# Batch 0's first eight heads scored in fp32 from rows placed SBUF to SBUF

## The diff under test

Query and key columns are ordered so that heads 0 to 7 of a row kind lie on 32 neighbouring partitions. For batch 0's first two groups the unsplit fp32 rows (`c_full`, `e_rot`) are copied from SBUF to SBUF into `first`, twice, at partitions 0 and 32; their products are fp32, of 8 rows (9 with the maximum), alternating between the two strips. Their maxima are transposed and placed unsplit. Heads 8 to 15 of batch 0 are written and read back as before. Every device-memory write is cut in two halves of heads. The second batch's projections and splits move into the steps before group 0's key scores, the linear weight's quantisation ahead of them all. Several late tiles share memory with `first`.

```diff
-ROW_WRITES = 1 + PARTS
+ROW_WRITES = 2 * (1 + PARTS)
+DIRECT = 2
+def is_direct(n):
+    return 0 <= n < DIRECT
...
+        first = sb("first", [P, 2 * FIRST, T])
+        q_first, k_first = first[:, 0:FIRST, :], first[:, FIRST:2 * FIRST, :]
...
# sync
+            def place_first(r, rows, src):
+                sp.dma_start(q_first[r + rows:r + rows + DE, :, :], src[0:32, :]).then_inc(first_placed[r // 32], 16)
+                sp.dma_start(k_first[r + rows:r + rows + DE, :, :], src[64:96, :]).then_inc(first_placed[r // 32], 16)
+            sp.wait_ge(first_ones_set, 1)
+            sp.wait_ge(c_full_ready, 1)
+            place_first(0, 0, c_full)
+            sp.wait_ge(e_rot_ready, 1)
+            place_first(0, DE, e_rot)
+            place_first(32, 0, c_full)
+            place_first(32, DE, e_rot)
...
             write_plain(0, 0)
-            sp.wait_ge(c_written, 16 * ROW_WRITES)
-            sp.wait_ge(e_written, 16 * ROW_WRITES)
-            place_heads(0, 0, HG, quarter_placed)
-            place_heads(0, HG, HALF, half_placed[0])
-            place_heads(0, HALF, H, half_placed[1])
-            write_plain(1, 1)
+            write_rotary(0, 0)
+            sp.wait_ge(c_written, row_writes(0))
+            sp.wait_ge(e_written, row_writes(0))
+            place_heads(0, HALF, HALF + HG, quarter_placed)
+            place_heads(0, HALF + HG, H, half_placed[1])
# tensor, query_scores
+                rows = slice(0, STACK)
+                if is_direct(m):
+                    r = 32 * (s % 2)
+                    rows = slice(r, r + DH)
+                    q, k = q_first, k_first
+                    if m == 0 and s < 2:
+                        pe.wait_ge(first_placed[s], 16 * 4)
...
-                    pe.matmul(bank[:, i * width:(i + 1) * width], q[0:STACK, h, qb * P:(qb + 1) * P],
-                              k[0:STACK, h, 0:width], start=(i == 0), stop=False, skip_group_check=True)
+                    pe.matmul(bank[:, i * width:(i + 1) * width], q[rows, h, qb * P:(qb + 1) * P],
+                              k[rows, h, 0:width], start=(i == 0), stop=False, skip_group_check=True)
# tensor, key_scores
+                rows = slice(0, P)
+                if is_direct(n):
+                    r = 32 * (u % 2)
+                    rows = slice(r, r + DH + 1)
+                    q, k = q_first, k_first
...
-                    mm = pe.matmul(ps_t[:, col:col + T - kb * P], k[:, h, kb * P:(kb + 1) * P],
-                                   q[:, h, kb * P:T], start=True, stop=True, skip_group_check=True)
+                    mm = pe.matmul(ps_t[:, col:col + T - kb * P], k[rows, h, kb * P:(kb + 1) * P],
+                                   q[rows, h, kb * P:T], start=True, stop=True, skip_group_check=True)
# tensor, step
+                        if b == -1 and (g, s) == (2, 5):
+                            pe.wait_ge(bank_taken["projC"], 1)
+                            first_product(1, 0, "projC")
+                        if b == -1 and (g, s) == (2, 7):
+                            pe.wait_ge(bank_taken["v"], 1)
+                            first_product(1, 2, "projR")
# scalar
+            act.wait_ge(bank_ready["projC"], 1)
+            nc.scalar.activation(c_full[:], first_banks[0][0], ACT.Copy).then_inc(c_full_ready, 1)
# vector, step and opening
+                        if (b, g) == (-1, 3) and s in second_at:
+                            second_at[s](1)
...
-            first_parts(0)
-            first_parts(1)
             quantise_linear_weight()
+            nc.vector.memset(k_first[0:64, :, :], 1.0).then_inc(first_ones_set, 1)
+            dve.wait_ge(w_loaded["rotary"], 16 * 4)
+            for part in first_order:
+                part(0)
```

More of the change, by code:

```diff
@@ L54 @@
 HALF = H // 2
-ROW_WRITES = 1 + PARTS
+ROW_WRITES = 2 * (1 + PARTS)
+DIRECT = 2
+FIRST = DIRECT * HG
 HALF_READS = PARTS + 1
@@ L101, in is_later, with row_writes, max_writes @@
     return not isinstance(b, int) or 2 <= b < NB
+def is_direct(n):
+    return 0 <= n < DIRECT
+def row_writes(b):
+    return 16 * (ROW_WRITES * b + ROW_WRITES // 2)
+def max_writes(m):
+    return 16 * (m + min(m, DIRECT))
 def is_group(n):
@@ L171, in sem, with late, late_rows @@
             return ctx.enter_context(nc.semaphore(name))
+        first = sb("first", [P, 2 * FIRST, T])
+        q_first, k_first = first[:, 0:FIRST, :], first[:, FIRST:2 * FIRST, :]
+        first_maxT = [sb(f"first_maxT{i}", [HG * TB, P]) for i in range(DIRECT)]
+        def late(i):
+            return first[:, i, :]
+        def late_rows(i):
+            return first[:, i, :].rearrange("p (t c) -> p t c", t=TB)
         q_stack = [sb(f"q_stack{i}", [P, H, T], BF16) for i in range(2)]
@@ L190, in build @@
         maxT = [sb(f"maxT{i}", [PARTS * HG * TB, P], BF16) for i in range(2)]
-        o_sb = sb("o_sb", [P, T])
+        o_sb = late(0)
         inv_sum = sb("inv_sum", [P, TB, HG, 2])
[L193 to L200, removed]
+        y = first[:, 9, :].rearrange("p (t h d) -> p t h d", t=TB, h=H)
+        yT = late(1)
+        x_res = late_rows(3)
+        r1 = late_rows(4)
+        x1 = late_rows(5)
+        x1b = late_rows(6)
+        r2 = late_rows(7)
+        out_sb = late_rows(8)
         stats = [sb(f"stats{i}", [P, TB, 6]) for i in range(2)]
@@ L216, in build @@
         xq = sb("xq", [P, T])
-        xqT = sb("xqT", [P, T])
+        xqT = late(2)
         ident = sb("ident", [P, P])
@@ L233, in build @@
         w_downT = probs[1][:, 0:3, :]
-        q_rows = nc.dram_tensor("q_rows", (2, PARTS, DH, H * T), BF16).ap()
-        k_rows = nc.dram_tensor("k_rows", (2, PARTS, PARTS, DH, H * T), BF16).ap()
+        q_rows = nc.dram_tensor("q_rows", (2, 2, PARTS, DH, HALF * T), BF16).ap()
+        k_rows = nc.dram_tensor("k_rows", (2, 2, PARTS, PARTS, DH, HALF * T), BF16).ap()
         sq_ps = [ps(f"sq_ps{i}", [P, 2, T]) for i in range(2)]
@@ L244, in build @@
         first_banks = [(sk_ps[0][:], sk_ps[1][:], sq_ps[0][:, 0, :]),
-                       (sq_ps[0][:, 1, :], sq_ps[1][:, 0, :], sq_ps[1][:, 1, :])]
+                       (sk_ps[0][:], sk_ps[1][:], o_ps[:])]
+        first_mT_ps = misc[0:HG * TB, 0:P]
+        c_full = r_sb
         last_yT = [sq_ps[0][:, h, 0:T // 2] for h in range(2)]
@@ L259, in build @@
         ones_set = sem("ones_set")
+        first_ones_set = sem("first_ones_set")
+        c_full_ready = sem("c_full_ready")
+        first_placed = [sem(f"first_placed{i}") for i in range(2)]
         consts_set = sem("consts_set")
@@ L335, in row_view, with q_dst, k_dst @@
             return rows[:, row:row + DE, :].rearrange("i d (h t) -> (d h) i t", t=T)
[L337 to L341, removed]
+        def q_dst(par, two, row):
+            return row_view(q_rows[par, two], row)
+        def k_dst(par, two, row, i):
+            return row_view(k_rows[par, two][:, i], row)
         block = ctx.enter_context(nc.Block())
@@ L357, in _ @@
             sp.dma_start(xT[0][:], xT_dram[0]).then_inc(xT_loaded, 16)
-            sp.dma_start(rotary_sb[:], rotary).then_inc(w_loaded["rotary"], 16)
+            for i in range(4):
+                sp.dma_start(rotary_sb[32 * i:32 * (i + 1), :, :].rearrange("p k t -> p (k t)"),
+                             rotary.rearrange("(s d two h) k t -> s two d h (k t)", s=2, two=2, h=HALF)[i // 2, i % 2]) \
+                  .then_inc(w_loaded["rotary"], 16)
             load_down(2, w_loaded["v"])
@@ L363, in _, with write_rows @@
             sp.dma_start(bias_sb[:], ffn_b.partition_broadcast(P)).then_inc(w_loaded["late"], 16)
[L365 to L369, removed]
+            def write_rows(b, par, parts, row, written):
+                for two in range(1 if b == 0 else 0, 2):
+                    p0 = 32 * two
+                    sp.dma_start(q_dst(par, two, row), parts[p0:p0 + 32, :, :]).then_inc(written, 16)
+                    for i in range(PARTS):
+                        sp.dma_start(k_dst(par, two, row, i), parts[64 + p0:64 + p0 + 32, :, :]) \
+                          .then_inc(written, 16)
             def write_plain(b, par):
@@ L373, in write_plain @@
                 settle(sp, settled)
-                write_rows(par, c_parts[par], 0, c_written)
+                write_rows(b, par, c_parts[par], 0, c_written)
             def write_rotary(b, par):
@@ L378, in write_rotary @@
                 settle(sp, settled)
-                write_rows(par, e_parts[par], DE, e_written)
+                write_rows(b, par, e_parts[par], DE, e_written)
             def place_heads(par, h0, h1, placed):
-                q_src = q_rows[par].rearrange("i d c -> (i d) c")[:, h0 * T:h1 * T]
-                k_src = k_rows[par].rearrange("j i d c -> (j i d) c")[:, h0 * T:h1 * T]
+                half = h0 // HALF
+                c0, c1 = (h0 - HALF * half) * T, (h1 - HALF * half) * T
+                q_src = q_rows[par, half].rearrange("i d c -> (i d) c")[:, c0:c1]
```

(127 more changed lines are left out.)

9 lines of the change are left out of this document (4 added, 5 removed).

## The computation

```python
q_lat = (x @ Wq_down).reshape(b, t, H, L)      # the same for k_lat, v_lat
q_c = einsum('bthl,ld->bhtd', q_lat, Wq_up_c)  # q_e, k_c, k_e, v the same way
q = concatenate([q_c, rope(q_e)], -1); k = concatenate([k_c, rope(k_e)], -1)
scores = where(causal, einsum('bhqd,bhkd->bhqk', q, k) * DH ** -0.5, -inf)
y = softmax(scores) @ v
x = layernorm(x + y @ Wc)
out = layernorm(x + mx_fp6_quantise(x) @ mx_fp6_quantise(weight).T + bias)
```

## Where the time went without the edit

| | |
|---|---|
| time, median of 3 (lowest, highest) | 421.23 us (418.25, 421.7) |
| the profiled execution: time, span | 420.0 us, 418.5 us |
| TensorE busy (matmul) | 369.9 us, 88% |
| VectorE, ScalarE, GpSimd busy | 321.0, 250.1, 226.1 us |
| granted TensorE clock, mean of the span | 0.946 |

### Profiler output for the unedited kernel

One profiled execution on the slowest core, in us unless ns is written; L12 is line 12 of the kernel. 1 busy time (PEld: TensorE's weight loads), 2 busy tenths in 40 slices (PEclk: granted clock), 3 DMA queues, 4 the chain that ended last, 5 costly groups with the idle time before them and its releaser, 6 DMA issues.

```text
span 418.5 us, 8150 instructions
## 1 busy us (share of the span) xinstructions
PE 369.9 (88%) x2869; PEld 192.6 (46%) x2869; DVE 321.0 (77%) x536; ACT 250.1 (60%) x497; POOL 226.1 (54%) x406
## 2 busy tenths in 40 slices
PE   8934998999989999899989998999899999987652
PEld 5612444445544554455445543554455445542322
DVE  3356876667798888978797889788987798768485
ACT  1230066776776778667857786677666676668400
POOL 9700033734477648764776467845786438546313
PEclk9985589999999999999999999999999999999956
DMA  8167437514741375236632754167404710001000
GB/s 239 34 150 204 125 76 183 126 52 109 177 97 53 86 184 129 60 80 133 121 79 68 176 116 103 53 151 152 106 27 116 184 33 28 3 4 51 2 25 25
DMA packets 31704, 40.99 MB, mean 98 GB/s; under 512 B 4128, under 2 KB 28064, under 8 KB 29504
## 3 DMA queue, kind: packets, MB, share of 16 engines
q1 hardware_dynamic: 30832, 39.69, 39.1%
q10 hardware_dynamic: 832, 0.79, 0.8%
HBM read 25.40 MB, written 14.68 MB: 96 GB/s over the span
## 4 chain that ended last, share of the span: by engine, by line
PE 51%; DVE 23%; POOL 7%; issue 6%; DMA 5%; ACT 5%; ACTq 1%; POOLq 0%; SPq 0%; DVEq 0%
PE sq_ps L575 11%; PE o_ps L625 11%; DVE neg_max L897 10%; PE sk_ps L600 10%; PE sq_ps L579 4%; PE misc L517 4%; DMA q_stack<-maxT 3%; POOL r_odd L1275 2%; PE misc L474 2%; PE misc L549 2%; ACT x L758 2%; DVE t_q L1011 1%; POOL r_odd L1271 1%; PE misc L540 1%; DMA k_rows<-e_parts 1%
## 5 line engine op out<-in xcount | busy, mean ns | idle before, releaser
L897 DVE TENSOR_REDUCE neg_max<-sq_ps 128x2 f32<-128x1024 f32 (+2 forms) x192 | 195.1, 1038 | 54.9 <-PE sq_ps L579 53.6
L795 ACT ACTIVATE probs<-sk_ps 128x512 f32<-128x512 f32 x320 | 183.3, 595 | 68.3 <-PE sk_ps L600 64.7
L575 PE MATMUL sq_ps<-k_stack,q_stack 72*128 72x512 bf16 (+3 forms) x512 | 118.9, 313 | 9.4 <-DVE neg_max L897 7.3
L600 PE MATMUL sk_ps<-q_stack,k_stack 128*128 128x512 bf16 (+3 forms) x512 | 116.2, 302 | 7.9 <-ACT probs L795 4.9
L1207 POOL TENSOR_SCALAR_AFFINE_SELECT probs<-probs 128x512 f32<-128x512 f32 x64 | 43.0, 671 | 95.0 <-ACT probs L795 95.0
L625 PE MATMUL o_ps<-probs,v_aug 128*32 128x512 f32 (+3 forms) x1024 | 88.4, 441 | 3.3 <-POOL probs L1220 3.0
L579 PE MATMUL sq_ps<-neg_mask,ident_bf 128*128 128x128 bf16 (+2 forms) x352 | 88.8, 252 | 0.0
L575 PEld LDWEIGHTS sq_ps<-k_stack,q_stack 72*128 72x128 bf16 x512 | 46.9, 100 | 73.6 <-DVE neg_max L897 28.9
L600 PEld LDWEIGHTS sk_ps<-q_stack,k_stack 128*128 128x128 bf16 x512 | 42.5, 98 | 49.5 <-ACT probs L795 19.1
L1157 POOL TENSOR_SCALAR max_parts<-neg_max 128x16 bf16<-128x16 f32 x32 | 6.6, 205 | 61.2 <-DVE neg_max L897 61.2
L579 PEld LDWEIGHTS sq_ps<-neg_mask,ident_bf 128*128 128x128 bf16 x352 | 35.6, 101 | 5.6 <-issue 0.3
(11 more groups left out here) (159 smaller groups left out, 432.2 us busy)
## 6 DMA issues: line engine op xcount, KB each, us to landing
k_stack<-k_rows SPq DMA_DIRECT2D x15, 576.0 KB
q_stack<-q_rows SPq DMA_DIRECT2D x45, 192.0 KB
k_rows<-c_parts SPq DMA_DIRECT2D x24, 192.0 KB, 3.3
k_rows<-e_parts SPq DMA_DIRECT2D x21, 192.0 KB, 3.2
xT<-in_xT_dram SPq DMA_DIRECT2D x8, 256.0 KB, 2.7
x_res<-in_x_dram SPq DMA_DIRECT2D x8, 256.0 KB, 2.9
out_dram<-out_sb SPq DMA_DIRECT2D x7, 256.0 KB, 3.7
probs<-in_downT_dram SPq DMA_DIRECT2D x3, 512.0 KB, 5.9
```

The costliest lines, as they stand in the source:

```text
L575: pe.matmul(bank[:, i * width:(i + 1) * width], q[0:STACK, h, qb * P:(qb + 1) * P], k[0:STACK, h, 0:width], start=(i == 0), stop=False, sk ...
L600: mm = pe.matmul(ps_t[:, col:col + T - kb * P], k[:, h, kb * P:(kb + 1) * P], q[:, h, kb * P:T], start=True, stop=True, skip_group_check=True)
L795: nc.scalar.activation(probs[g % 2][:, s // 2, half:half + T], sk_ps[s % 2][:], ACT.Exp, scale=SCALE).then_inc(exp_ready, 1)
L897: nc.vector.tensor_reduce(dst, src, AX.X, ALU.max, negate=True).then_inc(sq_taken, 1)
```

## A guess before measuring

Only the opening was taken to act: 24.7 + 20 + 1.8 = 46.5 us to the first key scores, then 23 us for groups 0 and 1, group 2 at 69.7 against 70.8; about 1 us gained, 419.5 us, range 413 to 428.

## Timing with the edit

Slower: a run takes 19.1% more time than it did.

The changed kernel takes 500.63 us (median of 4 runs, 496.48 to 501.88); the kernel before took 419.74 us beside it. The ratio is 1.191, with a 95% interval of 1.181 to 1.201: 81 us slower, where a gain of about 1 us was forecast. The profiled execution took 501.41 us, its span is 499.7 us, and the granted clock of the whole span is 0.855.

What follows compares the result with a forecast made beforehand.

Steps and rivals of the forecast that it cites:

- the clock: TensorE in the opening: gaps shrink to some 2 us, so the granted clock was expected to stay at 1.00.
- a fallen clock: During the fp32 scores: a clock falling to 0.50 would cost more than the 7 us of key strips not overlapping; no chance given.
- The start of the scores: Batch 0's first score product: moves 12 us earlier, as eight small SBUF-to-SBUF transfers should land near 24.5 us.
- The query scores: Groups 0 and 1: 5120 fp32 columns cost about 9.1 us a group, 10 with masks, no overlap; two late projections add 1.8.
- The overlap of the key scores: Key scores of groups 0 and 1: strips overlap, four of five key tiles paired, 5.3 us a group against 2.1.
- Behind the opening: From group 2's key scores on, forecast to start at 69.7 us against 70.8: nothing changes.

## Review

### Why the prediction was wrong

**The main cause: the clock.** The forecast said that TensorE's gaps would shrink to some 2 us, and that the granted clock would therefore stay at 1.00 through the fp32 scores; all products were priced at 1.00. Both halves of that step failed. Ahead of the scores the gap grew: from 26 to 38 us TensorE worked for 2.3 of 12 us, and the clock was at 0.50 from 22 us on. And without gaps the clock did not come back: from 38 to 140 us TensorE was busy for 101 of 102 us, and the clock stood at 0.50 (1.2 GHz) all that time. The second half is the one that counts, and the reason is how little of the array's height the new products span: 8 or 9 of its 128 rows, inside a strip of 32. With the same columns and number type over all 128 rows, zeros in the added rows of one operand, and the start unchanged, the clock was back within 4 us of the first product and the kernel took 447.3 us instead of 500.6. With TensorE kept busy by full-height products until the scores, so that they began at 1.00, the clock fell after two 8-row products and the time stayed at 500.2 us. These are single runs, but the 53 us are ten times the spread of the changed kernel's own runs (496.5 to 501.9).

In the two stretches that hold the new products, full height is worth 50 of the 81 us: 48.1 us of query scores shrink to 23.7, and 54.5 us with the key scores to 28.9. This is not exactly the clock's price, since the full-height products give up the overlap of the strips and, at the same clock, are a little shorter (mostly 0.86 or 0.91 us against 1.05 for 512 columns at 1.00). An estimate of that price is half of the two stretches, 51 us, as TensorE worked through them nearly without a gap. Of the 81.2 us of span in all, 1.6 lie ahead of the scores, 68.3 in the two stretches (102.5 us against 34.2 before) and 11.3 behind them. The forecast named a fallen clock in half a sentence, without a time, and left it out of the range. Whether the eight rows themselves count, the strip of 32 or the alternation between two strips stays open: the full-height products changed all of this at once.

The Trainium skill, on the page "TensorE: Matmul & The Clock Gate", section "What's actually happening", says that activity of TensorE, judged by how busy it has been, releases the throttle on its clock. This case's traces agree for the full-height products and disagree for the 8-row ones, where 10.00 busy us of 10.00 went with 0.50; the measurement decides.

**The start of the scores: 24.5 us forecast, 38.2 measured.** So they began 1.6 us later than before the change, not 12 earlier. Three things were missed. This is the timeline of VectorE in the changed kernel (start us, us, engine, line, operation, tiles, idle before it):

```profile
5.53 4.82 DVE L1003 TENSOR_SCALAR mx_scale<-amax 128x4 f32<-128x4 f32 x1
...
11.44 0.94 DVE L1009 TENSOR_SCALAR c_even<-pow 128x128 f32<-128x128 f32 x1
...
13.38 0.29 DVE L1011 TENSOR_TENSOR r_even<-t_q,c_even 128x128 f32<-128x128 f32 x1
...
16.10 3.47 DVE L1162 MEMSET first<- 64x4096 f32 x1 [0.79 <-issue]
19.50 0.62 DVE L948 TENSOR_TENSOR e_cos<-sk_ps,rotary_sb 128x512 f32<-128x512 f32 x1
...
20.82 0.69 DVE L964 TENSOR_TENSOR e_rot<-e_cos,e_sin 128x512 f32<-128x512 f32 x1
```

First, the quantisation of the linear weight, moved ahead of the rows, took 10.1 us instead of 3.8. Its four-element mx_scale took 4.82 us, where before the change it took 0.17 at 31 us, with GpSimd idle; here it ended at 10.35, just as GpSimd's run of memsets of q_stack did (7.17 us from 3.15). The page "GPSIMD Engine Reference" of the Trainium skill, section "1. Specifications", says that GpSimd shares its SBUF interfaces with VectorE, with contention for VectorE instructions in a two-port mode or with two SBUF inputs. The trace agrees as to the contention in these two times, though it does not show the mode of mx_scale, which has one input; it does not agree for two inputs, since r_even<-t_q,c_even took 0.29 us beside a GpSimd memset and 0.29 before the change without one. With the memset of the key tile behind it, the rotated rows were ready at 21.5 us, about 2 us later than before.

Second, the SP queue took 0.63 to 0.69 us to issue each placement, and issued the last of eight at 24.88.

Third, and most, the placement itself: eight transfers of 64 KB, from 19.60 to 38.17 us, are 28 GB/s; eight row writes of 96 KB, issued behind them on the same queue, moved in the same time. While those writes ran, from 28 to 30 us, the engines moved 192 GB/s at a DMA share (mean busy share of the 16 DMA engines) of 0.93; from 22 to 26 and from 32 to 38 us, with placements alone, the share was 0.21 to 0.27. With four transfers instead of eight the scores began at 30.7 us.

On why the share is that low, the Trainium skill's page "DMA: Bandwidth & Descriptors", section "Why a DMA increments its semaphore by 16 and not by 1", says that a transfer uses the largest number of engines, at most 16, that divides the outer dimension of both sides. The destination here is four partitions deep and the source 32, which by that rule gives an estimate of 4 of 16 engines; the trace's share of about a quarter agrees.

**The query scores: 20 us for two groups and 1.8 for two projections forecast, 23.7 measured at a restored clock.** That no strips overlap here was right: a full-height mask follows each product. The kernel with 128-row products took 23.7 us, the first 3 to 4 at half clock. The size was nearly right, for the clock that was assumed. In the changed kernel itself the same stretch took 48.1 us, at 0.50.

**The overlap of the key scores: 5.3 us a group forecast, 16 measured at half clock, which is 8.0 at full.** The forecast had four of five key tiles paired. It took that from the value products, whose strips are of 32 columns, where those of the key scores are of rows. The timeline of TensorE in the changed kernel:

```profile
86.21 2.07 PE L683 MATMUL sk_ps<-first 9*128 9x512 f32 x2
...
89.39 2.08 PE L683 MATMUL sk_ps<-first 9*128 9x384 f32 x6
...
92.37 2.07 PE L683 MATMUL sk_ps<-first 9*128 9x384 f32 x4
94.38 0.38 PE L587 MATMUL misc<-ident,neg_max 128*16 128x128 f32 x1
94.69 2.07 PE L683 MATMUL sk_ps<-first 9*128 9x512 f32 x2
```

The six instructions that share 2.08 us are the second and third of the group's ten tiles, on the two strips, together in the time of one. So strips of rows do overlap, but only 2 of the 4 pairs come about (the other is the sixth and seventh): in the other two a transpose or a projection stands between the tiles. Ten tiles take eight turns of 2.00 us at half clock, 16 us a group, or an estimated 8.0 at full clock.

**Behind the opening: nothing forecast, 11.3 us measured.** The forecast said that nothing changes there, and passed over that the row writes are cut in two for every batch. With that part alone, and the reads that go with it, the kernel before took 424.4 us against 419.0 (2 to 8 us slower). The placed maxima then arrive late for group 2 in most batches, as in these lines of the changed kernel's chain of waits:

```profile
176.70 7.84 DMA q_stack<-maxT
...
312.72 7.25 DMA q_stack<-maxT
```

In two batches the clock gave way for a while behind such a wait, as in this stretch of the changed kernel (granted clock 0.71), and those batches took 47.5 and 48.5 us; two others took 44.6 and 45.0, and before the change most took 43.9. That this makes the rest of the 11.3 us was read from the trace and not tried.

```profile
319.00:323.00 4.00, 2.99 (x14) 0.76 (x15) 0.60 (x2) 1.47 (x3) 2.96 (x8) 0.71 0.81 166
```

**What is left without the clock.** Even with full-height products and one copy, whose scores begin 5.9 us earlier than before the change, the kernel took 438.2 us against 417.3 (one run each). Its query scores take 24.5 us against 15.0, its first two groups 28.7 against 19.2, and the rest 352.7 against 347.7. An fp32 product of 512 columns costs mostly 0.86 to 1.05 us against 0.22, and that is more than the 5.9 us that the removed round trip through device memory gave back.

### What to carry to other kernels

Price a product by its height as well as its columns: here a long run of fp32 products over 8 or 9 rows of the array held TensorE at half its clock while it was busy throughout, and took it down from full, so read the granted clock beside the busy time. Where few rows are real, compare the same product over all 128 rows with zeros in one operand; here that alone was worth 53 us, though the change as a whole still lost 21 us with it and a single copy. Before a detour through device memory is replaced by SBUF-to-SBUF transfers, look at how many partitions they end in, and what else of the engine that feeds them has been moved ahead of them.

### What the runs showed of the hardware

- Products of 8 rows in fp32 took the granted clock from 1.00 to 0.50 after two products of 512 columns, each followed by a full-height mask of 128 columns, and held it there for 100 us of nearly unbroken work, full-height masks, projections and value products among them. Whether few-row bf16 products do the same, from how many rows on it stops, and whether the 32-row strips matter, was not tried.
- Rows of zeros count: 128-row fp32 products with 119 or 120 zero rows in one operand brought the clock back within 5 us.
- At 1.00 a 512-column fp32 product of 8 rows took 1.05 us, one of 128 rows mostly 0.86 or 0.91.
- Two 9-row products on the two strips ran side by side in the time of one (2.00 us at 0.50) where no full-height product stood between them. The stretches that hold such pairs, two among ten tiles, stayed at 0.50 too.
- Transfers from 32 partitions into 4 kept the DMA share at 0.21 to 0.27: eight of 64 KB took 18.6 us, four 10.9 us, with row writes moving in part of that time.
- A VectorE operation of four elements a partition took 4.82 us beside GpSimd's memsets and ended when they did; with GpSimd idle it took 0.17. Operations with two SBUF inputs took 0.29 us either way.
